# The unit behind each layer norm multiplied by the high activation halves first and the low ones second, in a decoder layer on eight cores

**Profile.** One profiled execution on the slowest core, in us unless ns is written; L12 is line 12 of the kernel. 1 busy time (PEld: TensorE's weight loads), 2 busy tenths in 40 slices (PEclk: granted clock), 3 DMA queues, 4 the chain that ended last, 5 costly groups with the idle time before them and its releaser, 6 DMA issues.

```text
span 406.2 us, 7833 instructions; the slowest of 8 cores (403.4 to 406.2 us)
## 1 busy us (share of the span) xinstructions
PE 390.1 (96%) x2768; PEld 343.6 (85%) x2768; DVE 272.4 (67%) x670; ACT 235.7 (58%) x561; POOL 129.6 (32%) x142
## 2 busy tenths in 40 slices
PE   6697999989999999999999999999999999999996
PEld 6697999955555798899999999799999999999994
DVE  2559999858877664654545547748986867776752
ACT  2487776766464575766657668256564646464630
POOL 3765201026471365677457577120000000000000
PEclk9696999999999999999999999999999999999999
DMA  7863679202222845142132224123876666667301
GB/s 168 269 204 92 173 208 246 73 0 81 79 77 77 227 136 151 34 152 82 54 106 80 77 80 126 31 81 86 230 224 197 199 182 208 195 196 193 119 0 45
DMA packets 11621, 53.19 MB, mean 131 GB/s; under 512 B 1792, under 2 KB 2576, under 8 KB 11584
## 3 DMA queue, kind: packets, MB, share of 16 engines
q1 hardware_dynamic: 10832, 52.05, 44.3%
q0 software_dynamic: 192, 0.41, 0.7%
q10 hardware_dynamic: 560, 0.24, 0.2%
HBM read 52.24 MB, written 0.46 MB: 130 GB/s over the span
## 4 chain that ended last, share of the span: by engine, by line
PE 87%; DVE 5%; ACT 4%; DMA 2%; issue 1%; ACTq 0%; POOL 0%; DVEq 0%
PE bank L186 24%; PE bank L187 23%; PE bank L188 23%; PE bank L676 7%; PE bank L764 2%; PE bank L624 2%; DMA norm_w<-in_norm_w_dram 2%; PE bank L650 1%; PE bank L698 1%; PE bank L662 1%; PE bank L523 1%; ACT w_hi L905 1%; DVE conv L1386 1%; PE bank L534 1%; PE bank L636 1%
## 5 line engine op out<-in xcount | busy, mean ns | idle before, releaser
L186 PE MATMUL bank<-xt,w_hi 128*128 128x224 f32 x476 | 133.9, 281 | 3.6 <-DVE conv L1386 2.6
L187 PE MATMUL bank<-xt,w_hi 128*128 128x224 f32 x476 | 132.5, 278 | 0.0
L188 PE MATMUL bank<-xt,w_lo 128*128 128x224 f32 x476 | 132.0, 277 | 0.0
L905 ACT ACTIVATE w_hi<-w_raw 128x512 fp32r<-128x512 f32 x176 | 101.4, 622 | 4.3 <-DMA w_raw<-in_w_dram 4.3
L186 PEld LDWEIGHTS bank<-xt,w_hi 128*128 128x128 f32 x476 | 93.0, 195 | 7.4 <-issue 4.7
L187 PEld LDWEIGHTS bank<-xt,w_hi 128*128 128x128 f32 x476 | 93.0, 195 | 1.7 <-issue 0.2
L188 PEld LDWEIGHTS bank<-xt,w_lo 128*128 128x128 f32 x476 | 93.1, 196 | 0.0
L1178 POOL TENSOR_TENSOR w_lo<-w_raw,w_hi 128x512 fp32r<-128x512 f32 x59 | 74.9, 1290 | 50.8 <-ACT w_hi L905 50.6
L1310 DVE TENSOR_TENSOR w_lo<-w_raw,w_hi 128x512 fp32r<-128x512 f32 x117 | 76.5, 708 | 1.7 <-ACT w_hi L905 1.7
L1147 ACT ACTIVATE silu<-bank 128x224 f32<-128x224 f32 x33 | 11.8, 357 | 53.0 <-PE bank L188 53.0
L1673 DVE TENSOR_TENSOR scaled<-silu,scale 128x224 f32<-128x224 f32 (+3 forms) x41 | 15.9, 389 | 27.7 <-ACT silu L1147 27.6
(11 more groups left out here) (191 smaller groups left out, 754.1 us busy)
## 6 DMA issues: line engine op xcount, KB each, us to landing
w_raw<-in_w_dram SPq DMA_DIRECT2D x63, 768.0 KB, 4.9
w_raw<-in_w_dram SPq DMA_DIRECT2D x3, 256.0 KB, 10.1
c_raw<-in_ctx_t_dram SPq DMA_DIRECT2D x2, 376.0 KB, 7.0
x<-in_x_dram SPq DMA_DIRECT2D x2, 224.0 KB, 4.0
out_dram<-x SPq DMA_DIRECT2D x2, 224.0 KB, 2.5
b_out<-in_b_out_dram POOLq DMA_DIRECT2D x1, 224.0 KB, 11.3
par<-in_par_dram ACTq DMA_DIRECT2D x1, 148.0 KB, 3.5
mask_raw<-in_mask_dram POOLq DMA_DIRECT2D x1, 82.0 KB, 12.1
```

The source lines that it names most:

```text
L186: pe.matmul(out, w_hi, x_hi, start=start, stop=False)
L187: pe.matmul(out, w_hi, x_lo, start=False, stop=False)
L188: return pe.matmul(out, w_lo, x_hi, start=False, stop=stop)
L905: act.activation(hi(unit), raw(unit), ACT.Copy).then_inc(hi_done["act"], 1)
```

**Starting point.**

- time, median of 3 runs: 410.14 us
- profiled execution: its own time, and the span of its slowest core: 409.18 us, 406.2 us
- TensorE busy (share of the span): 390.1 us (96%)
- VectorE, ScalarE, GpSimd busy: 272.4, 235.7, 129.6 us
- TensorE's share of the chain that ended last: 87%
- first norm (transposes, L534): 12.5 to 15.9 us
- second norm: 145.5 to 147.7 us
- third norm: 259.8 to 264.2 us
- longest wait of TensorE on a norm's result: 4.9 us, on ScalarE's L918 in the first norm

**Task.**

```python
x = x + mixer(layernorm(x))            # state-space mixer: 37 column units of W_in, 16 of W_out
x = x + attention(layernorm(x), ctx)   # 16 query heads, 8 key/value heads
x = x + ffn(layernorm(x))              # router over 8 experts (top 2), shared expert, 33 units
# layernorm(x) = (x - mean) / sqrt(var + 1e-5) over 512 columns
```

**Modification.** The banks of the first two norms' transposes change, `ln_steps` follows the true order of VectorE's steps, the second block's shift is left out (VectorE subtracts the mean and then multiplies), and the unit behind each norm is done in two passes. Two waits of `turn_norm` go with the banks, and the fillers write to bank 6 in the first norm and bank 3 in the third, where three stand instead of six.

```diff
+def matmul_high(pe, out, w_hi, w_lo, x_hi, start):
+    pe.matmul(out, w_hi, x_hi, start=start, stop=False)
+    pe.matmul(out, w_lo, x_hi, start=False, stop=False)
...
     def ln_bank(m):
-        return banks[((4, 5), (6, 7), (7, 6))[m // NB][m % NB]]...
+        return banks[((2, 3), (0, 1), (7, 6))[m // NB][m % NB]]...
...
     def ln_steps(m, n):
         before, i = m // NB * NB, m % NB
-        if before == NB:
-            return 7 * before + (3 * (i + 1) if n == 3 else 3 * NB + 4 * (i + 1))
-        return 7 * m + n
+        if before < 2 * NB:
+            return 13 * (m // NB) + (3 * (i + 1) if n == 3 else 3 * NB + 4)
+        return 13 * 2 + (n if i == 0 else 7 + 3)
...
             def turn_norm(m):
                 wait_normed(pe, m)
-                if m == NB:
-                    pe.wait_ge(v_lo_done, 3)
-                elif m == NB + 1:
-                    pe.wait_ge(k_lo_done, 3)
...
+            def fresh_high(unit, out, m):
+                wait_split(pe, unit)
+                pe.wait_ge(ln_hi, m + NB)
+                for k in range(KD):
+                    matmul_high(pe, out, *weight(unit, k), xt_hi[:, k, :], k == 0)
+
+            def fresh_low(unit, out, m):
+                pe.wait_ge(ln_lo, m + NB)
+                for k in range(KD):
+                    ins = pe.matmul(out, weight(unit, k)[0], xt_lo[:, k, :], start=False, stop=k == KD - 1)
+                return ins
...
-            keep_busy(5, banks[2])
-            pe.wait_ge(ln_lo, NB)
-            project(0)
+            keep_busy(5, banks[6])
+            fresh_high(CHUNKS[0], proj_bank(0)[:, 0:TOK], 0)
+            fresh_low(CHUNKS[0], proj_bank(0)[:, 0:TOK], 0).then_inc(proj_done, 1)
             project(1)
...
-            pe.wait_ge(ln_lo, 2 * NB)
-            for head in range(4):
+            fresh_high(("q", 0), q_bank(0), NB)
+            fresh_low(("q", 0), q_bank(0), NB).then_inc(q_done, 1)
+            for head in range(1, 4):
                 queries(head)
...
             logits_of(0)
             turn_norm(2 * NB + 1)
-            keep_busy(6, banks[2])
+            keep_busy(3, banks[3])
+            fresh_high(("gate", 0), gu_bank(0)[:, 0:TOK], 2 * NB)
             logits_of(1)
+            fresh_low(("gate", 0), gu_bank(0)[:, 0:TOK], 2 * NB)
...
-                ln_link(dve.scalar_tensor_tensor(ln_shift[:, a], ln_mv[:, m, 0:1], -1.0, ln_rstd[:, a], ALU.mult, ALU.mult))
+                if m % NB == 0:
+                    ln_link(dve.scalar_tensor_tensor(ln_shift[:, a], ln_mv[:, m, 0:1], -1.0, ln_rstd[:, a], ALU.mult, ALU.mult))
...
-                dve.tensor_scalar(xn[:, m % NB, :], x[:, m % NB, :], ln_rstd[:, m:m + 1], ln_shift[:, m:m + 1],
-                                  ALU.mult, ALU.add).then_inc(ln_xn_dve, 1)
+                dve.tensor_scalar(xn[:, m % NB, :], x[:, m % NB, :], ln_mv[:, m, 0:1], ln_rstd[:, m:m + 1],
+                                  ALU.subtract, ALU.mult).then_inc(ln_xn_dve, 1)
```

More of the change, by code:

```diff
@@ L425, in ln_bank @@
     def ln_bank(m):
-        return banks[((4, 5), (6, 7), (7, 6))[m // NB][m % NB]][:, 0:KD * T].rearrange("p (k t) -> p k t", k=KD)
+        return banks[((2, 3), (0, 1), (7, 6))[m // NB][m % NB]][:, 0:KD * T].rearrange("p (k t) -> p k t", k=KD)
     def tok(b):
@@ L582, in values, with weight @@
                 ins.then_inc(v_done, 1)
+            def weight(unit, k):
+                w = slice(k * P, (k + 1) * P)
+                return hi(unit)[:, w], lo(unit)[:, w]
+            def fresh_high(unit, out, m):
[8 more added lines that the diff above has]
+                return ins
             def project(c):
@@ L596, in _ @@
             pe.wait_ge(zeros_made, 1)
-            keep_busy(18, banks[2])
+            keep_busy(18, banks[6])
             pe.wait_ge(ident_in, 16)
             turn_norm(0)
-            keep_busy(2, banks[2])
+            keep_busy(2, banks[6])
             turn_norm(1)
-            keep_busy(5, banks[2])
-            pe.wait_ge(ln_lo, NB)
-            project(0)
+            keep_busy(5, banks[6])
+            fresh_high(CHUNKS[0], proj_bank(0)[:, 0:TOK], 0)
+            fresh_low(CHUNKS[0], proj_bank(0)[:, 0:TOK], 0).then_inc(proj_done, 1)
             project(1)
@@ L854, in gate_up @@
                 for o, kind in ((0, "gate"), (TOK, "up")):
+                    if c == 0 and kind == "gate":
+                        continue
                     if c == 0 and kind == "up":
```

**Outcome.** Change in run time: -0.68%.

In 20 runs the changed kernel took 408.09 us (406.08 to 410.08) where the kernel before took 410.75 us beside it: a ratio of 0.9932 with a 95% interval of 0.9914 to 0.9949, so 2.8 us less (2.1 to 3.5). In a later comparison it took 405.05 against 408.74 us, ratio 0.9903 (0.9882 to 0.9923), so 4.0 us less (3.1 to 4.8).

What follows compares the result with a forecast made beforehand. TensorE, busy for 96% of the span, was taken to bound the kernel. Gains of 0.7 us at the first norm and 0.9 us at the third, 1.6 us off 410.1, gave 408.5 us, range 407.0 to 410.3.

Steps and rivals of the forecast that it cites:

- The second block's root waited falsely for the first block's shift: First norm: root runs during first block's refinement, shift of 0.93 us goes, second transposes begin 0.9 us sooner.
- If the rise keeps its time, half of the gain is lost: First norm: work moved forward meets a clock of 0.52; if its rise isn't earlier, half is lost; counted 0.7 us.
- Splitting the first projection gives nothing: First projection behind the first norm: five fillers run past 17.6 us, after both halves are there; no gain.
- Nothing at the second norm: Second norm: TensorE never waits for it, so split, other banks and dropped waits give nothing.
- 0.9 us from the gate unit's two passes at the third norm: Third norm: three fillers and eight products replace six fillers, four products remain after the second logits; 0.9 us off.
- the shift's 0.2 us swallowed: Third norm: leaving out the second block's shift saves 0.2 us, mostly swallowed by the high products.
- The gain reaches the end: Feed-forward stage: no transfer and no other engine holds TensorE, so the sum of 1.6 us reaches the end.
- The way to the other side: Wait on a convolution, 33.9 to 40.2 us: another half-clock stretch loses 3 us, giving 411.5 us; slower by over 0.3%: 0.06.

Runs made afterwards that it cites:

- the norm parts alone: Kernel before with the new step counts and without the second block's shift; banks, fillers and product order as before: 405.61 us against 409.18, ratio 0.9921.

**Why the prediction was right, and where its sum was too small.**

The prediction said 408.5 us with a range of 407.0 to 410.3, and 408.09 was measured. It expected 1.6 us less; the kernel is 2.8 us faster than the one before in the same runs, and 4.0 us in the later comparison, more than the 3.1 us at the edge of the range. That the time came within 0.4 us is in part luck: the kernel before took 410.75 us beside it, not the 410.1 that the sum started from.

**The main cause of the measured outcome is that the first norm ends sooner.** With the new step counts and without the second shift alone, every product left in its old order, the kernel took 405.61 us against 409.18, 3.2 us less (2.2 to 4.2). With the two passes, the banks and the fewer fillers alone it took 407.70 us against the same 409.18, 1.6 us less (0.8 to 2.5), and its first norm was as long as before.

- *The second block's root waited falsely for the first block's shift, and the shift and the normalising pass met GpSimd's splits; the transpositions would come 0.9 us sooner.* Right. From the second block's variance to its first transposition it was 4.55 us before and 3.60 after. With the counts corrected alone it was 3.59, with the shift left out alone 3.89: either hides the other, since the first transpositions and two fillers bound TensorE from there on.
- *"If the rise keeps its time, half of the gain is lost. I count 0.7 us."* This is the term that was mis-sized. From the second block's variance to the start of the dt step, ScalarE's first exponential behind the first projection, the median core took 11.29 us before, 10.03 after and 9.72 with the norm parts alone: 1.3 and 1.6 us. The granted clock did not keep its time. Its stretch at 0.50 lasted 6.8 us on every core of the profile before, and on 23 of 24 cores in the three profiles with the old first norm. In the five profiles in which the counts, the shift or both were changed it lasted 3.4 us on 21 of 40 cores (on one of them it began only at 19.9 us, behind the norm). Even without the shorter stretch nothing was lost: in the two profiles of the changed kernel the eight cores with 6.8 us needed 10.35 us in the median, 0.9 less than before, and the eight with 3.4 us needed 9.52, 1.8 less. With the norm parts alone the spread was the same: 9.5 us on four cores with the short stretch and 10.4 on the fifth, 9.9 to 10.7 on the three with the long one. What makes the clock rise sooner wasn't isolated by a run, but the traces of all 64 cores line up with TensorE's idle time: it stood idle for at most 0.35 us of the stretch on the 22 cores where that was short, and for 0.46 to 2.85 us on the 42 where it was long. In the kernel before 0.45 to 0.67 us of idle time stood between the two sets of transpositions. With the counts, the shift or both changed it was gone, or at most 0.35 us, and the stretch was short where it began at most 0.3 us ahead of the first transposition, and long where it began 0.5 us or more ahead, while TensorE still waited; so it was on three of the eight cores of the norm parts' profile.
- *Splitting the first projection gives nothing, the fillers run past both halves.* Right: both halves stood at 15.77 us and the first product came at 16.36.
- *Nothing at the second norm.* Right: from its first transposition to the copy of the first query it took 10.70 us before and 10.70 us with the two passes and the new banks.
- *0.9 us from the gate unit's two passes at the third norm, the shift's 0.2 us swallowed.* Too large in the first, too small in the second. From the second block's first transposition to TensorE's transposition of the router's logits it was 4.01 us before and 3.50 after. The low halves stood 0.44 us before the eight high products ended, so only half of those was hidden: 0.5 us. The shift's 0.19 us came in full (3.82 to 3.63 us), because it lies ahead of the transposition. Together 0.7 us, a little under what was forecast.
- *The gain reaches the end.* Right: from TensorE's transposition of the router's shares to the end it took 131.6 us in the median core of every profile.
- *The way to the other side: a further half-clock stretch behind the convolution, 3 us.* At 6.8 us it costs 1.3 us (46.08 instead of 44.77 us from the dt step to the mixer's first segments), and it became rarer: by their mean clocks 2 of 32 cores of the changed kernel in the later comparison had it, 24 of 96 of the kernel before. A second stretch of 3.4 us became more frequent, on 8 of the 40 cores with a changed first norm against 1 of the 8 before, and took that part to at most 44.9 us on cores without a stretch at 0.81. With fillers in that wait and no other change the long ones were gone and the kernel was 0.6 us faster (0.0 to 1.3).

What stays open: the terms in the traces give 1.8 us for the norm parts (1.6 + 0.2) and 2.2 us is the fall of the median core (404.5 to 402.3), while the time fell by 3.2 and the slowest core by 2.8. Fewer cores with a second half-clock stretch of 6.8 us may account for part of the rest (39 of 112 cores before, 1 of 32 with the norm parts); removing them with fillers in the wait took 0.7 us off the slowest core. The remainder isn't attributed. Nor is it known how often the kernel before met stretches at 0.81 in the first comparison, which had the smaller gain. The changed kernel met more than one profile shows: in its 20 runs there cores 0 to 3 had a median mean clock of 0.977, cores 4 to 7 one of 0.988, and the slowest core was among the first four in 18; in the later comparison the median of all cores was 0.992.

**What to carry to other kernels.**

Where one engine's waits count another's steps, check the counts against the true order of issue: a count too high is no race and shows only as idle time ended by an instruction that the waiter doesn't need. Correct all counts of an engine together: the old count for ScalarE's normalising of the first block was seven, while the shift that it reads is VectorE's tenth step, and only the root ahead of it on ScalarE, which waited for ten, kept it in order. Two edits ahead of the same bound don't add up; here the counts gave 2.6 us, the shift 2.7 and both 3.2. Ahead of the first real products at a low clock, price a gain at both ends of where the clock may rise, for half of the cores can go one way and half the other.

**What the runs showed of the hardware.**

A one-column VectorE operation can cost a microsecond: the shift on 112x1 took 0.93 us while GpSimd's splits ran and 0.16 us elsewhere, and when it was gone an addition on 128x1 took 1.23 us in the same place, with nobody waiting for it. The pass on 112x512 took 0.55 us when it began 0.15 us ahead of GpSimd, whose first split then took 1.52 us instead of 1.27, and 1.19 to 1.50 us when it began behind. The Trainium skill, "SBUF — State Buffer", section "SBUF: two separate sides", describes an exclusive lock on the port pair that VectorE and GpSimd share, held for a whole instruction by whichever starts first. The trace agrees in that whichever began second ended late: with the counts alone the pass began at 11.89 us and ended at 13.39, 0.3 us behind the first of GpSimd's two splits (11.83 us and 1.27), and with the shift left out alone it ended at 13.64 us, again 0.3 us behind it. That is less than the 0.55 us of the pass by itself, so not all of its work was held back.

A third level of the clock appears, 0.81, on all eight cores for 8 to 15 us in one profile (on two of them twice) and on cores 2 to 5 for 159 us in another. It comes and goes for the same kernel. The Trainium skill, "TensorE: Matmul & The Clock Gate", section "Seeing it yourself", tells of a peak-current limiter that takes a whole die to 13/16 of the clock. The level agrees; the extent doesn't, since two cores of each die kept the full clock in the second profile. There the cores went in pairs (2 and 3 for 159.3 us, 4 and 5 for 158.6 us).

A stretch at half clock of 6.8 us behind the wait on a convolution cost 1.3 us; VectorE was busy for 6.25 of 6.3 us in it, and core 0, at full clock, waited for it again in that stretch and soon behind it, for 0.21 and 0.97 us.
